# Graph layer on one core: two reorderings in step 2, on GpSimd and on VectorE

## The diff under test

In step 2, GpSimd's block sums of pair 3's x and its split of `x_lo` come ahead of its four sums of the `wo` weights instead of behind them. On VectorE, the four sums of the `wx` weights, which stood ahead of the counts and of the label rows (`sum_labels`), now stand behind them and behind `bias_step`. In all other steps the order stays as it was.

```diff
@@ VectorE, step
                 if i == HEAD:
 
-                    weights_sums()
                     count_add(i)
                     count_invert(i)
                     count_ratio(i)
...
                 if i == HEAD:
                     nc.vector.tensor_tensor(bias_step[:, :], half_bias[:, :], vec_rows[:, 0:512], ALU.subtract)\
                         .then_inc(bias_ready, 1)
+                    weights_sums()
@@ GpSimd, step
                 q, m = i - LAG_GATES, i - LAG_MIX
 
+                if has_pair(i + 1):
+                    k = i + 1
+                    sum_blocks(k, up, up(16 * (k // 2 + 1), 8))
+                    pool.wait_ge(xhi_ready, up(k - 1))
+                    nc.gpsimd.tensor_tensor(*split_lo(x_lo[:, k % XRING, :, :], x_f[:, k % 2, :, :],
+                                                      x_hi[:, k % XRING, :, :])).then_inc(xlo_ready, 1)
                 if i == HEAD:
                     pool.wait_ge(masks_ready, 4 * D)
                     pool.wait_ge(wx_sum, 4)
...
-                if has_pair(i + 1):
-                    k = i + 1
-                    sum_blocks(k, up, up(16 * (k // 2 + 1), 8))
-                    pool.wait_ge(xhi_ready, up(k - 1))
-                    nc.gpsimd.tensor_tensor(*split_lo(x_lo[:, k % XRING, :, :], x_f[:, k % 2, :, :],
-                                                      x_hi[:, k % XRING, :, :])).then_inc(xlo_ready, 1)
```

## What the kernel has to compute

```python
GRAPHS, N, H, D = 64, 128, 256, 4
# x (64, 128, 256) f32 is hid, adj (64, 128, 128) int32
labels = jnp.arange(1, D + 1)
mask = (adj[None] == labels[:, None, None, None]).astype(dt)
weight = mask / (jnp.sum(mask, axis=-1, keepdims=True) + EPS)
agg = jnp.einsum('dbmn,bnh->bmdh', weight, hid).reshape(B, N, D * H)
out = relu(agg @ Wd.T + bd)
r = sigmoid(_linear(out, Wri, bri) + _linear(hid, Wrh, brh))
z = sigmoid(_linear(out, Wzi, bzi) + _linear(hid, Wzh, bzh))
n = tanh(_linear(out, Wni, bni) + r * _linear(hid, Wnh, bnh))
out = (1.0 - z) * n + z * hid
return (out - mean(out)) / sqrt(var(out) + LN_EPS) * gamma + beta
```

## The kernel as it stood

| What | Value |
|---|---|
| time, median of 3 runs | 536.41 us (535.61 to 536.52) |
| the profiled execution's own time | 535.25 us |
| its span | 533.4 us |
| TensorE (PE) busy | 511.1 us, 96% of the span |
| VectorE (DVE) busy | 429.5 us, 81% |
| ScalarE (ACT) busy | 387.2 us, 73% |
| GpSimd (POOL) busy | 296.7 us, 56% |
| chain of waits, TensorE's share | 89% |
| TensorE from 20 to 80 us, idle before `p_bank` L396, put down to "issue" | 6.3 us in 4 waits, longest 3.9 us |
| TensorE from 20 to 80 us, idle before the transposes L404, for `out_rows` L1070 | 1.7 us in 1 wait |

### Its profile

One profiled execution on the slowest core, in us unless ns is written; L12 is line 12 of the kernel. 1 busy time (PEld: TensorE's weight loads), 2 busy tenths in 40 slices (PEclk: granted clock), 3 DMA queues, 4 the chain that ended last, 5 costly groups with the idle time before them and its releaser, 6 DMA issues.

```text
span 533.4 us, 10541 instructions
## 1 busy us (share of the span) xinstructions
PE 511.1 (96%) x3035; PEld 465.4 (87%) x3035; DVE 429.5 (81%) x1073; ACT 387.2 (73%) x733; POOL 296.7 (56%) x308
## 2 busy tenths in 40 slices
PE   8977899999999999999999999999999999999992
PEld 3766789999999999999999999999999999999992
DVE  4864588888888888888988888898888889878777
ACT  4827777777777777777777777777777777777682
POOL 2755555565655556565555656555565655555335
PEclk9998999999999999999999999999999999999998
DMA  8221112212210221221022122102212210210111
GB/s 300 83 71 50 34 40 67 71 50 70 70 54 37 69 69 49 69 69 52 37 69 69 49 69 69 56 33 69 69 49 69 69 51 37 69 39 21 39 42 59
DMA packets 20261, 33.42 MB, mean 63 GB/s; under 512 B 2256, under 2 KB 6992, under 8 KB 20240
## 3 DMA queue, kind: packets, MB, share of 16 engines
q1 hardware_dynamic: 19872, 32.38, 19.0%
q10 hardware_dynamic: 288, 0.52, 0.3%
q0 software_dynamic: 80, 0.26, 0.1%
HBM read 24.77 MB, written 8.39 MB: 62 GB/s over the span
## 4 chain that ended last, share of the span: by engine, by line
PE 89%; DVE 4%; issue 2%; DMA 1%; ACT 1%; POOL 1%; POOLq 0%; ACTq 0%; DVEq 0%
PE y_bank L359 32%; PE alpha L359 24%; PE gamma L359 12%; PE p_bank L396 11%; PE beta L359 7%; PE t_bank L404 3%; DMA shared<-in_wdT 1%; PE t_bank L385 1%; DVE y_lo L984 1%; DVE wx_lo L979 1%; DVE masks L966 0%; DVE wd_lo L990 0%; POOL shared L1514 0%; ACT x_hi L707 0%; PE mix L359 0%
## 5 line engine op out<-in xcount | busy, mean ns | idle before, releaser
L1449 POOL TENSOR_TENSOR x_lo<-x_f,x_hi 128x1024 fp32r<-128x1024 f32 x29 | 75.9, 2617 | 86.3 <-ACT x_hi L785 86.3
L741 ACT ACTIVATE y_hi<-y_bank 128x512 fp32r<-128x512 f32 x120 | 71.9, 599 | 55.8 <-PE y_bank L359 55.8
L359 PE MATMUL y_bank<-wd_hi,x_hi 128*128 128x512 f32 x252 | 102.2, 405 | 0.0
L359 PE MATMUL y_bank<-wd_lo,x_hi 128*128 128x512 f32 x252 | 99.9, 397 | 0.0
L359 PE MATMUL y_bank<-wd_hi,x_lo 128*128 128x512 f32 x252 | 99.8, 396 | 0.0
L1060 DVE TENSOR_TENSOR y_lo<-y_bank,y_hi 128x512 fp32r<-128x512 f32 x120 | 81.7, 681 | 11.8 <-ACT y_hi L741 11.6
L396 PE MATMUL p_bank<-y_hi,masks 128*128 128x256 f32 x256 | 67.3, 285 | 7.9 <-issue 6.3
L1471 POOL TENSOR_TENSOR o_lo<-o_sums,o_hi 128x512 fp32r<-128x512 f32 x30 | 38.7, 1291 | 50.3 <-ACT o_hi L837 50.3
L396 PE MATMUL p_bank<-y_lo,masks 128*128 128x256 f32 x256 | 66.6, 283 | 0.0
L396 PEld LDWEIGHTS p_bank<-y_hi,masks 128*128 128x128 f32 x256 | 48.3, 189 | 10.5 <-issue 8.8
L359 PEld LDWEIGHTS y_bank<-wd_lo,x_hi 128*128 128x128 f32 x252 | 47.6, 189 | 11.0
(11 more groups left out here) (244 smaller groups left out, 1402.0 us busy)
## 6 DMA issues: line engine op xcount, KB each, us to landing
x_f<-in_xT SPq DMA_DIRECT2D x32, 256.0 KB, 2.6
x_rows<-in_x SPq DMA_DIRECT2D x32, 256.0 KB, 3.0
out<-shared SPq DMA_DIRECT2D x31, 256.0 KB, 2.0
adj_in<-in_adjT SPq DMA_DIRECT2D x32, 128.0 KB, 2.3
shared<-in_wgT SPq DMA_DIRECT2D x2, 576.0 KB, 6.2
shared<-in_wdT ACTq DMA_DIRECT2D x2, 256.0 KB, 5.1
vec_rows<-in_vectors SPq DMA_DIRECT2D x1, 512.0 KB, 6.2
shared<-in_wgT SPq DMA_DIRECT2D x2, 192.0 KB, 6.8
```

Of the source, the lines that this page charges most:

```text
L359: done = nc.tensor.matmul(dst, m, w, start=(first and t == 0), stop=(last and t == 2), skip_group_check=inside)
L741: nc.scalar.activation(y_hi[:, g, half(b)], y_bank[b][:, :], ACT.Copy)\
L1449: nc.gpsimd.tensor_tensor(*split_lo(x_lo[:, k % XRING, :, :], x_f[:, k % 2, :, :], x_hi[:, k % XRING, :, :])).then_inc(xlo_ready, 1)
```

## A guess before measuring

Step 2 was taken as bounded by TensorE's 3.89 us wait before pair 2's first label products, not its work. The terms 5.3 + 1.7 - 0.5 = 6.5 us gave 530.0 us, range 528.3 to 532.5.

## On the chip

Faster: a run takes 1.1% less time than it did.

| | before | after |
|---|---|---|
| time, median | 536.01 us (535.59 to 536.52, 4 runs) | 530.27 us (530.06 to 530.66, 4 runs) |
| ratio, 95% interval | | 0.9893 (0.9876 to 0.991) |
| span of the profiled execution | 533.4 us | 528.2 us |
| TensorE busy | 511.1 us | 510.0 us |
| chain of waits, TensorE's share | 89% | 89% |

The account below looks back on a forecast made before the run.

Parts of the forecast that it names:

- The first term: In step 2, pair 2's first label products on TensorE start at 38.3 instead of 43.57: 5.3 us gained.
- The second term: In step 2, the `y_bank` group and the products, slower after TensorE's long wait, give back 1.7 us if it shrinks.
- The third term: In step 2, the scale behind ScalarE's T1 and T2 copies makes TensorE wait: about 0.5 us lost.
- That the lead would last through the later steps: After step 2, the steps are full of TensorE work, so the gain should stay: 6.5 us.
- The way to slower: In step 2, late x delays GpSimd's `wo` sums to 50 from 39.4; ScalarE's copies stand 2.3 us longer: about 539 us.

## Looking back

### Why the prediction was right

The prediction said 530.0 us; 530.27 us was measured (536.01 before, ratio 0.9893, interval 0.9876 to 0.991).

**The main cause is the place of pair 3's block sums in GpSimd's list.** They stood behind GpSimd's four sums of the `wo` weights. ScalarE's `x_hi` copy of pair 3 waited for them until 41.21, and the `y_hi` copy that TensorE needed for its label products (the `p_bank` products of pair 2) came behind `x_hi` in ScalarE's list. With only these block sums moved ahead of the `wo` sums, GpSimd's `x_lo` split left behind them and VectorE as before, the kernel took 529.73 us against 535.99. The prediction named this chain, and its times for it held: the sums of x from 29.5 to 31.3 (29.27 to 31.17 measured), `y_hi` at 34.2 (34.16).

**The first term, 5.3 us earlier at the first label products, was 1 us too large: 4.34 us was measured.** The step that failed is that VectorE's label rows (`out_rows`), and all behind them, move ahead by the full 2.04 us of the four `wx` sums. The label rows moved by 1.07 us (35.88 to 34.81), because `ratio`, an instruction of four elements a partition ahead of them, lasted 0.81 us before and now lasts 1.94 us, beside GpSimd's `x_lo`. So the `wx` sums end at 38.5 instead of 37.6, and `y_lo`, which stands behind them and which the label products need, is as much later. With `x_lo` moved behind the `wo` sums, `ratio` took 0.16 us and the first label products started at 37.70 instead of 39.23. The sign was already in the trace before: there too `ratio` ended 0.02 us behind a GpSimd instruction, the first `wo` sum. The Trainium skill, page SBUF — State Buffer, section Who interferes with whom, states that a VectorE instruction with two SBUF inputs contends with a GpSimd instruction that reads SBUF. The section SBUF: two separate sides of that page of the Trainium skill states that of two such instructions the one which starts first gets the shared ports for its whole length, and the other blocks. The traces agree: `x_lo` starts at 32.34 and `ratio` at 32.95, and `ratio` ends at 34.89, `x_lo` at 34.87.

**The second term, 1.7 us that comes back when TensorE does not fall idle, was 1.48 us.** That is the step from 4.34 us at the label products to 5.82 us at the `mix` products. Before, TensorE worked there at a granted clock of 0.52 after 3.89 us without work; now it stays at 1.00.

**The third term, a loss of 0.5 us behind ScalarE's copies of the weights' sums T1 and T2, was 0.55 us in the lead, of which 0.31 us is the wait that was named.** The lead shrinks from 5.82 us at the `mix` products to 5.37 at the scaled `p_bank` products and to 5.27 at the `alpha` products of step 3. TensorE's wait for the scale is 0.31 us; no run shows what the rest comes from.

**The total came out nearer than its terms, and part of that is luck.** By the trace the sum is 4.34 + 1.48 - 0.55 = 5.27 us where 6.5 had been forecast, and the spans differ by 5.2 us. By the medians the gain is 5.74 us, with an interval of 4.8 to 6.6, so the forecast was 0.76 us too large; but it was taken off 536.41 us, the median of three runs, and with a fourth run that median is 536.01, 0.40 lower. The two errors partly cancel.

**That the lead would last through the later steps held**, with 5.27 us at step 3's start and 5.2 us at the end. The waits of TensorE that the profile lists behind that point come to 2.0 us in both kernels.

**The way to slower, pair 3's x landing late, did not come about.** It had landed by 29.27, when GpSimd began on it, and the last `wo` sum ended at 42.82, in time for ScalarE's copies of these sums, which began at 42.99.

**The two halves are not a sum.** With GpSimd's order alone changed the kernel took 533.81 us (2.2 us faster than 535.99), with VectorE's alone 537.77 us (1.8 us slower), yet together they give 5.7 us. VectorE's half alone delays the `wo` sums, which stood ahead of pair 3's x on GpSimd: the wait before the label products grew from 3.89 to 7.46 us. GpSimd's half alone puts `x_lo` beside the first `wx` sum, which then lasts 2.76 us instead of 0.55, and the transposes wait 3.91 us. In the full change `x_lo` meets `ratio` instead and holds it too, but the label rows no longer stand behind the `wx` sums: they come at 34.81 instead of 37.99, and the transposes wait 0.69 us. So VectorE's half is worth 3.5 us while `x_lo` is there to hold VectorE (533.81 - 530.27), and 0.6 us once `x_lo` is out of the way (529.73 - 529.15). The change as made is not the best of the orders tried: with `x_lo` behind the `wo` sums the kernel took 529.15 us.

### What to carry to other kernels

When a busy engine waits, follow the wait through the lists of the other engines to the first instruction that stands there out of turn; here four weight sums ahead of three short sums of x cost 6.3 us (535.99 - 529.73). Before moving work on GpSimd, look at what VectorE does in that stretch: here instructions with two SBUF inputs were held until the GpSimd instruction beside them ended, and a move that was right by its dependencies, GpSimd's half, brought 2.2 us with `x_lo` moved along and 6.3 us without it. Half of a change can be slower than nothing, so halves should be measured alone before one is kept or thrown away.

### What the runs showed of the hardware

A held VectorE instruction shows in the profile as a long instruction and not as idle time: four elements a partition took 0.16 us alone and 1.94 us beside `x_lo`, and in that time VectorE counts as busy. VectorE's busy time rose from 429.5 to 432.0 us with the same instructions: 1.13 us of that is `ratio`, and 1.44 us are two `wx_lo` splits that start at 46.09 after and at 51.37 before, which took 2.49 us beside GpSimd's work there and 1.05 us before. That these two were held the same way is read from the overlap and was not tried; TensorE's lead is no smaller behind them.

It goes the other way too. GpSimd's third `wo` sum took 1.37 us before, where VectorE's `bias_step`, with two SBUF inputs, had started at 36.79, and 1.02 us after, with no such instruction beside it:

```profile
36.97 1.37 POOL L1440 TENSOR_TENSOR shared<-shared 128x384 f32<-128x384 f32 x1
```

```profile
40.72 1.02 POOL L1446 TENSOR_TENSOR shared<-shared 128x384 f32<-128x384 f32 x1
```

TensorE's clock fell after the longer wait too: with VectorE's half alone, after 7.46 us without work, the trace shows 0.50 from 44 to 50 us, and the six `mix` products took 1.91 us. With pair 3's block sums alone moved, where TensorE had no such wait and the granted clock was 1.00 from 38 to 44 us, they took 1.05 us.
